# Hop 3 of a graph network kernel: the order of slab add and side work on VectorE, and initial sums made by GpSimd

**Profile.** One profiled execution on the slowest core, in us unless ns is written; L12 is line 12 of the kernel. 1 busy time (PEld: TensorE's weight loads), 2 busy tenths in 40 slices (PEclk: granted clock), 3 DMA queues, 4 the chain that ended last, 5 costly groups with the idle time before them and its releaser, 6 DMA issues.

```text
span 2992.0 us, 33704 instructions
## 1 busy us (share of the span) xinstructions
PE 2478.4 (83%) x12264; PEld 1717.7 (57%) x12264; DVE 1299.7 (43%) x3544; ACT 454.3 (15%) x963; POOL 866.6 (29%) x912
## 2 busy tenths in 40 slices
PE   4577777775666666689969998999999999999999
PEld 3456655654555555567745565565555556566665
DVE  8877867756765756442572124122000003131221
ACT  0201111101000000032231103330000010413222
POOL 0177777774777777320010000110000000000000
PEclk9989999987987988779989999999999999989999
DMA  3134344343434344110022221022111100000001
GB/s 105 58 101 135 103 139 139 104 139 110 125 119 140 103 139 139 46 50 0 27 74 70 65 74 38 32 85 70 57 50 50 36 1 4 18 11 11 11 11 43
DMA packets 77650, 211.87 MB, mean 71 GB/s; under 512 B 16445, under 2 KB 33845, under 8 KB 76073
## 3 DMA queue, kind: packets, MB, share of 16 engines
q0 software_dynamic: 40800, 111.47, 12.6%
q1 hardware_dynamic: 36681, 98.17, 9.9%
HBM read 169.10 MB, written 40.47 MB: 70 GB/s over the span
## 4 chain that ended last, share of the span: by engine, by line
PE 63%; DVE 15%; DMA 8%; issue 6%; POOL 5%; ACT 2%; DVEq 1%; SPq 0%; ACTq 0%; POOLq 0%
PE ps L1109 16%; PE ps L1145 13%; DMA rows<-table,src_i 8%; PE ps L1081 7%; PE ps L555 6%; POOL rows L494 5%; PE ps L1203 5%; PE ps L976 3%; PE ps L987 3%; DVE onehot L674 2%; DVE NN L1666 2%; DVE NN L1654 1%; PE ps L875 1%; PE ps L1165 1%; PE ps L813 1%
## 5 line engine op out<-in xcount | busy, mean ns | idle before, releaser
L494 POOL DMA_INDIRECT rows<-table,src_i x832 | 812.5, 977 | 390.1 <-issue 303.6
L555 PE MATMUL ps<-onehot,rows 128*128 128x128 f32 x3328 | 551.4, 308 | 213.0 <-DMA rows<-table,src_i 187.8
L555 PEld LDWEIGHTS ps<-onehot,rows 128*128 128x128 f32 x3328 | 521.1, 219 | 324.2 <-issue 213.5
L1109 PE MATMUL ps<-AS,WA 128*128 128x400 f32 (+1 forms) x768 | 257.8, 498 | 12.5 <-ACT NN L1347 6.1
L875 PE MATMUL ps<-NN 128*128 128x500 bf16 x416 | 169.1, 406 | 116.2 <-DVE NN L1655 100.6
L674 DVE TENSOR_SCALAR onehot<-iota_w,rel,wgt 128x128 f32<-128x128 f32 x848 | 230.1, 361 | 2.8 <-DVE iota_w L714 1.6
L1109 PEld LDWEIGHTS ps<-AS,WA 128*128 128x128 f32 x768 | 148.0, 193 | 121.2 <-ACT NN L1347 6.7
L1109 PE MATMUL ps<-NN,WA 128*128 128x400 f32 (+1 forms) x640 | 213.5, 495 | 1.0 <-ACT rows L1360 0.7
L2079 DVE SCALAR_TENSOR_TENSOR X<-ps,WA,X 128x256 f32<-128x256 f32 x150 | 72.6, 484 | 272.1 <-PE ps L1203 272.1
L1347 ACT ACTIVATE AS<-ps,small 128x400 f32<-128x400 f32 (+1 forms) x224 | 131.2, 586 | 334.7 <-PE ps L1109 334.7
L1109 PEld LDWEIGHTS ps<-NN,WA 128*128 128x128 f32 x640 | 122.4, 192 | 88.9 <-issue 1.6
(11 more groups left out here) (353 smaller groups left out, 3071.5 us busy)
## 6 DMA issues: line engine op xcount, KB each, us to landing
adjacency<-NN SPq DMA_DIRECT2D x8, 2550.0 KB, 9.3
onehot<-adjacency SPq DMA_DIRECT2D x40, 510.0 KB, 3.5
WA<-adjacency SPq DMA_DIRECT2D x40, 510.0 KB, 3.5
rows<-table,src_i POOLq DMA_INDIRECT x832, 2.7
table<-NN SPq DMA_DIRECT2D x10, 640.0 KB, 3.3
table<-WA SPq DMA_DIRECT2D x25, 256.0 KB, 2.0
WA<-in_experts SPq DMA_DIRECT2D x6, 768.0 KB, 4.1
X<-in_x SPq DMA_DIRECT2D x1, 3072.0 KB
```

Of the source, the lines that this page charges most:

```text
L494: nc.gpsimd.indirect_dma_start(slot_of(h, j, k), None, table[h - 1][:, :], bass.IndirectOffsetOnAxis(index, 0)).then_inc(gathered[h - 1][( ...
L555: mm = nc.tensor.matmul(EDGE[j % 2][:, c * P:(c + 1) * P], row[:, c * P:(c + 1) * P], onehot[:, j % 2 * U + k, :], start=(k == 0 and c == ...
L1109: mm = nc.tensor.matmul(o[:, 0:n.stop - n.start], weights[:, k, c * P:(c + 1) * P], src[:, k, n], start=(k == 0), stop=(k == chunks - 1))
```

**Starting point.**

| | us |
|---|---|
| median of 3 runs (lowest, highest) | 2993.53 (2991.62, 2995.46) |
| the profiled execution | 2993.78 |
| its span in the trace | 2992.0 |
| TensorE busy | 2478.4 (83%) |
| VectorE busy | 1299.7 (43%) |
| GpSimd busy | 866.6 (29%) |
| ScalarE busy | 454.3 (15%) |

**Reference program.**

```
def _gin_agg(h, src, dst, eps, n_nodes):
    agg = jax.ops.segment_sum(h[src], dst, num_segments=n_nodes)
    return (1.0 + eps) * h + agg

h = _gin_agg(x, src, dst, eps1, n)
h = jax.nn.relu(h @ W1a + b1a)
h = jax.nn.relu(h @ W1b + b1b)
...
q = jax.nn.softmax(q, axis=-2) * SCALE
k = jax.nn.softmax(k, axis=-1)
context = jnp.einsum('bhdn,bhen->bhde', k, v)
```

**Modification.** In `dense_sums` the side work of a piece that closes a slab comes after the slab's add, except for the last piece, where it stays ahead. The initial sums go from VectorE to GpSimd, between its last cast of the split and its waits for hop 3; a new semaphore, `sums_begun`, tells VectorE, which waits for all five ahead of the first slab's add. The addition of 1 to eps moves into `scale_attention_weights`.

```diff
@@ GpSimd, behind the casts of the split @@
+            pool.wait_ge(pv_full, V_FFN0)
+            pool.wait_ge(mix_sb, 7)
+            for g in range(GROUPS):
+                n = slice(g * GN, (g + 1) * GN)
+                nc.gpsimd.tensor_scalar(AT[:, 0:KC, n], NT[:, :, n], eps_c[:, 0:1], None, ALU.mult).then_inc(sums_begun, 1)
             gather_general(pool, 3)
@@ VectorE, scale_attention_weights @@
                 dve.wait_ge(wb_loaded, 160)
+                st.add(nc.vector.tensor_scalar(eps_c, eps_in, 1.0, None, ALU.add))
@@ VectorE, dense_sums @@
                 for i in range(PIECES):
-                    beside_pieces.get(i, lambda: None)()
+                    if i % GROUPS < GROUPS - 1 or i == PIECES - 1:
+                        beside_pieces.get(i, lambda: None)()
                     if i % GROUPS < GROUPS - 1:
                         continue
                     b = i // GROUPS
+                    if b == 0:
+                        st.settle()
+                        dve.wait_ge(sums_begun, GROUPS)
                     base = dve.value_load(slab_base[0:1, b:b + 1], min_val=0, max_val=WIDE - SLABW)
...
                         nc.vector.scalar_tensor_tensor(out=win, in0=EDGE[c][:, 0:SLABW], scalar=dense_ok, in1=win,
                                                        op0=ALU.mult, op1=ALU.add).then_inc(dense_added, 1)
+                    if i < PIECES - 1:
+                        beside_pieces.get(i, lambda: None)()
@@ VectorE, ahead of dense_sums @@
-            st.do(nc.vector.tensor_scalar(eps_c, eps_in, 1.0, None, ALU.add))
-            for g in range(GROUPS):
-                dve.wait_ge(nt_ready, 2 * T + (g + 1) * GROUP)
-                st.add(nc.vector.tensor_scalar(part_of(AT[:, 0:KC, :], g), part_of(NT, g), eps_c[:, 0:1], None, ALU.mult))
-            st.settle()
             dve.sem_inc(at_ready, 1)
             dense_sums()
```

More of the change, by code:

```diff
@@ L186, in build @@
         group_stored = [sem(f"group_stored{g}") for g in range(GROUPS)]
-        squared = sem("squared")
+        squared, sums_begun = sem("squared"), sem("sums_begun")
         row_stored = [sem(f"row_stored{i}") for i in range(4)]
```

**Outcome.** The kernel now needs 0.67% less time.

The changed kernel takes 2973.74 us (median of 4 runs, 2973.39 to 2974.85) against 2993.18 us for the kernel before on the same chip (4 runs, 2991.62 to 2995.46): ratio 0.9933 (changed over before), 95% interval 0.9919 to 0.9947. The forecast was 2967.8 us with a range of 2963 to 2977, so sign and range hold and the middle is 5.9 us too low. The profiled execution took 2973.64 us (span 2971.8 against 2992.0), so its trace accounts for 20.2 us. In it the lines have moved: products are L1086, query products L1010, the turn of queries L1017, the slab add L1970, GpSimd's initial sums L794, the norms L1872, the side work of a tile L1882 to L1887.

A forecast was written before the change was run, and what follows sets the result against it. The prediction took TensorE's hop 3 waits for VectorE (slab adds, tile 0's queries) and the slow-clock products behind stalls as the bound. Gains 20.9 + 2.0 + 3.1 = 26.0 us took 2993.8 to 2967.8 us, range 2963 to 2977.

The forecast's parts named there:

- Slab ends 9, 14, 19, 24: Hop 3, ends of these pieces: adding before side work removes TensorE's stalls and the slow products behind them, gaining 20.9 us.
- the clock does not come back: Rival: TensorE's remaining pauses keep the slow products in hop 3, about 7 us, giving 2975 us; chance 0.08.
- the stall only moves: Rival: side work behind the add holds the next turn as long; only the hop's start gains, 2991 us; chance 0.06.
- Piece 4: Slab end at piece 4: piece 5 starts 3.0 us after the query products start (t0), not 4.96; gain 2.0 us.
- Piece 34: Slab end at piece 34: attention-weight scaling behind the add ends about t0 + 1.6, wanted at t0 + 2.59; no cost.
- Initial sums on GpSimd: Start of hop 3: moving the sums starts VectorE's norms 4.3 us earlier; net of collisions, gain 3.1 us.
- I take 1.27: GpSimd's initial sums: 1.27 us per 1280-column instruction, from its fastest casts; 2.45 us from typical ones.
- Collisions: Four two-input VectorE operations beside GpSimd's sums lose about 0.3 us each, 1.2 in all; at dearest 5.1 us.
- The sums' due time: Sums due at 1561.0, ahead of slab 0's add at piece 4; predicted to end at 1552.7 or 1558.6, in time.
- the sums are late: Rival: at 4 us per GpSimd instruction, sums come 4 to 5 us late at slab 0: 2972 us; chance 0.13.
- Move up unchanged: Hops and experts after the changed stretch move earlier without changing length, since their waits are on this work.
- slower: Rival: waiting for GpSimd replaces all five stalls, from about 8 us an instruction; at 10 us, 3002 us; chance 0.05.

The follow-up runs named there:

- first run: Against the changed kernel: new order of add and side work kept, initial sums back on VectorE ahead of the norms; 2975.24 us, ratio 0.9931 to the kernel before.
- the run with GpSimd late: Against the changed kernel: GpSimd begins its sums only when the queries of tiles 0 and 1 are done; 2985.23 us, ratio 0.9967.
- the zeroings: Against the changed kernel: GpSimd writes zeros over the initial sums instead of multiplying, reading nothing; 2972.57 us, one time, no interval.
- the runs that freed VectorE: Against the changed kernel: GpSimd's sums begun after tiles 0 and 1's queries, 2985.23 us; or cut into twenty instructions of 320 columns, 2981.89 us.
- The runs with a delay: Against the changed kernel: four or eight small VectorE zeroings added between hop 3 and hop 4; 2978.04 and 2979.22 us, both ratio 0.9949.

**Why the prediction was right, and where it was not.**

**Slab ends 9, 14, 19, 24: right.** 20.9 us predicted, 20.9 measured. The cycle was to take 32.9 us at a clock of 1.00; it takes 32.87 at 1.00. So the reading of two prices, the stall and the slow products behind it, was right, and the rivals "the clock does not come back" and "the stall only moves" are ruled out for these slab ends. The order alone (first run) gives the whole gain.

**Piece 4: right.** Piece 5 begins at t0 + 2.91 where t0 + 3.0 was predicted, with a new wait of 1.29 us where 1.5 was. Putting the side work between the adds removed just that wait.

**Piece 34: right.** TensorE goes on at 1770.20 (t0), the scaled weights are there at 1771.08 + 0.47 = 1771.55, t0 + 1.35 where t0 + 1.6 was predicted, and TensorE takes them at 1772.79, t0 + 2.59, without a wait.

**Initial sums on GpSimd: wrong, by its price.** The step that failed is "I take 1.27": a cast's cost by column (0.85 ns) was set for a multiply by a column of scalars. It took 3.51 us, 2.5 ns a column from the two sizes run ((3.51 - 1.08) / 960), and the same without a neighbour on VectorE. My higher bound, the contended cast of 2.45 us, was too low as well. A price from a different operation was no bound at all. By the terms alone the range would have failed: with collisions at their dearest the sum gave 2971.7 us. The measured time lay inside because I had widened the high side for late sums and a low clock, and neither came: luck. The Trainium skill's GPSIMD Engine Reference, section Elementwise — side-by-side cycle accounting, had led me to an estimate of 2.8 us from its figure for two inputs; the measured 3.51 us for one input is above even that, and the measurement decides.

**Collisions: wrong, by their size.** I took 0.3 us each and gave a whole GpSimd instruction each as the upper end. They cost 1.7 to 2.3 us each, three of them on the path to the first turn: 2.35 for 0.18, 1.99 for 0.29, 2.60 for 0.29, in all 6.2 us more, against a start 4.25 us earlier. Of the difference of 1.9 us 0.9 was hidden, since VectorE's wait for ScalarE's exponentials shrank from 1.30 us (the run with GpSimd late) to 0.38, and the turn came 1.0 us later. One of the three, the norms, I had not counted, because it reads one operand. Two that I had counted, at the end of the split, cost VectorE nothing (1.28 us for the last three of L1835, as for L1829 before); they ran first, and GpSimd's first instruction took 3.94 us instead. The rule of the Trainium skill that I weighed, that whichever starts first holds for its whole instruction, was the better guide: with the true 3.51 us it allows anything up to that for each. It is not exact here: a two-input instruction came free 0.6 us before GpSimd's ended (1553.59 less its own 0.29, against 1553.90), with short GpSimd instructions the norms were not held at all, and beside the zeroings they were held longer than one. There the measurement decides. That its end of my interval, -0.8 us, is near the -0.6 that came is chance.

**The sums' due time: half right.** They were 3.5 us behind the predicted 1561.0 (1564.51), yet cost no stall, since the held norms and queries had made TensorE later still: t0 of piece 4 came at 1566.36, where the prediction has 1561.5. The rival "the sums are late" came true only in the runs that freed VectorE: waits of 13.5 and 10.2 us. I had worked out its price as if lateness and collisions were independent; in fact each us that the chain loses to collisions gives the sums a us more. That the sums were in time is luck.

**Behind hop 3: not in the sum.** "Move up unchanged" was wrong by 2.2 us, with no wait that says so, only a lower granted clock at the start of two stretches. My range had 2 us for what lies between runs, on the low side only; it belonged on both. The runs with a delay show that such a loss can come and go elsewhere without a change to the code that shows it.

Together 3.7 us (3.1 to -0.6) and 2.2 us are the 5.9 us by which the forecast was low. The rival "slower" needed 8 us an instruction and was far off.

**What to carry to other kernels.**

Where an engine has two pieces of work and the one in front is itself still waiting for its input, do the one that the next engine needs first: here the side work began no later for going second. Before work goes to GpSimd to spare VectorE, look for a gap in VectorE's own queue behind the urgent chain: 4.07 us there cost nothing, while 18.05 us on GpSimd held the chain that it was to free. And a price from another operation's row is an estimate without bounds; if the sum hangs on it, the range must reach well past it.

**What the runs showed of the hardware that I had not expected.**

- A VectorE instruction of 25 columns and one input, 0.11 to 0.18 us by itself, took 2.35 us beside a GpSimd multiply of 3.9 us and 1.74 us beside GpSimd's zeroings of 1.16 us, but 0.11 beside a multiply of 1.09 us. A two-input one of 128 columns took 1.99 and 2.60 us beside the multiply and 0.29 beside the zeroing.
- GpSimd's multiply of 128x1280 float32 by a column takes 3.51 us, over four times VectorE's (4.07 us for five), and 1.08 us for 320 columns. Its cast took 0.61 us for 512 columns at its fastest.
- Stretches of unchanged code, with the same pauses ahead of them, vary by up to 1.5 and 1.7 us between kernels that differ only far ahead of them. The granted clock at their start (0.97 against 0.93, 1.00 against 0.89) is the only difference that I found in the profiles.
